# Windowed attention on 8 cores: V returns from DRAM into a zero-preset block matrix, and group statistics exchange raw records

## The chip, the cores and the metric

One Trainium2 chip, all 8 cores, one launch. The batch of 8192 images is cut into 8 equal parts, 1024 images per core, and the cores exchange nothing. The metric is the device time in microseconds of the slowest core.

## The reference

```python
x = x + conv(_gn(x))            # x: (8192, 9, 9, 64) float32; _gn: 32 groups of 2 channels, over 9x9x2
# conv(x):
qkv = einsum('bhwc,oc->bhwo', x, w_qkv)                 # 3 x 64 outputs, 4 heads of 16
win = qkv[:, ri[:, None, :, None], ri[None, :, None, :], :]   # 4x4 windows of 3x3 pixels, stride 2
attn = softmax(q @ k.T * 16 ** -0.5 + bias)             # 9 x 9 per window and head
out = attn @ v
canvas = zeros(b, 9, 9, 64).at[windows].add(out)        # overlapping windows are summed
h1 = canvas @ w1.T + b1                                 # 32 channels
h1 = gelu(layernorm(h1) * ln_g + ln_b)                  # exact gelu
return h1 @ w2.T + b2
```

## The kernel before

A core works through 64 steps of 16 images. A step is four groups of images on the partitions by four pairs (`PAIRS`) in the columns, and most work of a step comes in two halves, `j` = 0 and 1. Everything is float32.

The program is a software pipeline written out by hand. Each of the five engines has a function `iteration(t)` that lists, for t from 0 to 69, what it does and in which order: the group norm of step t, the projections and `mask_k` and `put_v` of step t - 1 (`LAG_PROJ`), scores, softmax and `get_v` of step t - 2 (`LAG_SCORE`), `turn_w` and `attend` of step t - 3 (`LAG_AV`), `put_o`, `get_o` and `sum_canvas` of step t - 4 (`LAG_PUT`), `hidden` and what follows of step t - 5 (`LAG_HID`), gelu, output and store of step t - 7. So within one iteration the engines work on up to eight steps, and an engine takes its list strictly in order. ScalarE runs gelu for two steps at once in every second iteration (L501), which costs it a table load there and another back to exp (L464).

Data changes its layout three times through SyncE's one queue of DMAs:
- `mask_k` (L249) writes four copies of K, one per head, into `kmask`.
- `put_v` (L260) writes V of a step, 120 partitions of 6 x 128 elements, to `v_scr` in DRAM in four DMAs; `get_v` (L273) reads windows of it back into `vc` in four DMAs of 32 partitions each. `widen_v` (L670) on VectorE then multiplies `vc` by a mask of the heads' parity into the block matrix `vd`, in which a partition (a key and one of two heads) holds zeros under the other head's columns.
- `put_o` (L282) writes the attention's output `att` to `o_scr`, and `get_o` (L289) reads it back as `canvas`; `sum_canvas` (L649) on VectorE adds overlapping windows, and `hidden` (L839) on TensorE reads the sum.

SyncE's order in an iteration is: `put_o`, `get_v`, `mask_k` 0, `load_x` (L235), `get_o`, `put_v`, `mask_k` 1, `store` (L241).

TensorE's order is: `turn_w` 0 (L803), `scores` 0 (L786), `turn_x` 0 (L740), `project_v` 0 (L765), `hidden`, `attend` 0 (L816), `turn_w` 1, `project_qk` 0 (L752), output, variance, `attend` 1, `turn_w` 2, `scores` 1, `turn_x` 1, `project_v` 1, `attend` 2, `turn_w` 3, `project_qk` 1, output, spread, `attend` 3. An `attend` is 16 products with 32 weight columns each from `vd`, written in turn to four groups of 32 output partitions; each product shows as two instructions. ScalarE copies each `turn_w` out of PSUM (`copy_w`, L474), each `attend` (`copy_av`, L484), Q, K and V (`copy_q` L440, `copy_k` L458, `copy_v` L450) and `hidden` (`copy_hid`, L494). TensorE also runs a few matmuls that nobody reads (`keep_awake`, L871) in the first and last iterations.

The group norm: a partition holds one channel, a group is two neighbouring partitions. VectorE takes bn_stats and bn_aggr per partition, exchanges mean and variance with the neighbour by a shuffle, and combines both in six small instructions (`group_var`, L589 to L606); GpSimd raises the variance to -1/2 (L347).

## Time and profile before

| | us |
|---|---|
| three runs, slowest core | 1294.71 median, 1293.02 to 1301.05 |
| profiled execution, span of the slowest core (core 5) | 1294.3 |
| spans of the eight cores | 1276.2 to 1294.3 |
| busy TensorE matmul, weight load | 1077.7 (83%), 852.6 (66%) |
| busy VectorE | 1160.8 (90%) |
| busy ScalarE | 1081.0 (84%) |
| busy GpSimd | 883.9 (68%) |
| DMA queue of SyncE, share of 16 engines | 58.7% |

The profile is of one execution. Its span is that of the slowest core, and the time of a run is that of the slowest core too, so both can be set side by side. DVE is VectorE, ACT ScalarE, POOL GpSimd, SPq the DMA queue that SyncE fills, PE the matmuls and PEld the weight loads of TensorE. L260 is line 260 of the kernel before.

### The profile page before, as it was taken

To read this page: it belongs to the slowest core of one execution; us is meant where nothing else is said; L and a number is where in the kernel's file an instruction comes from. 1 tells how busy PE (TensorE), PEld (TensorE's weight loads), DVE (VectorE), ACT (ScalarE), POOL (GpSimd) and SP (SyncE) were. 2 spreads that over 40 slices of the span, in tenths; PEclk is the share of its full clock that TensorE was granted. 3 is DMA by queue.
4 is the path that set the end of the run, shared out by engine and by line. 5 is a ranking of instruction groups with operands and counts; after the bars stand their busy time and mean duration, and the time that the engine had idled before them with its cause. 6 is when DMAs were issued, how large, how long until landed. Compare 5 with 4: busy or idle time off the path is not lost.

```text
span 1294.3 us, 55561 instructions; the slowest of 8 cores (1276.2 to 1294.3 us)
## 1 busy us (share of the span) xinstructions
PE 1077.7 (83%) x21524; PEld 852.6 (66%) x21524; DVE 1160.8 (90%) x3785; ACT 1081.0 (84%) x2242; POOL 883.9 (68%) x1165
## 2 busy tenths in 40 slices
PE   7778988888888888888988888888888888888876
PEld 7656766666666666666766666666666666666665
DVE  6888999999899999999989999899999999989852
ACT  4778888889888888889888889888888888889872
POOL 5567667667677667668668667667667667667742
PEclk9998889989899998899988989898999899899899
DMA  3465666666656566666666566565665565566553
GB/s 85 114 167 145 157 170 165 154 160 167 160 163 175 156 164 166 157 176 159 153 165 163 160 166 169 151 168 158 164 173 163 153 172 161 155 165 166 150 145 89
DMA packets 311865, 202.83 MB, mean 157 GB/s; under 512 B 106290, under 2 KB 303410, under 8 KB 311604
## 3 DMA queue, kind: packets, MB, share of 16 engines
q1 hardware_dynamic: 311604, 199.27, 58.7%
q8 instruction: 173, 2.83, 0.9%
q14 instruction: 88, 0.72, 0.2%
HBM read 93.01 MB, written 82.58 MB: 136 GB/s over the span
## 4 chain that ended last, share of the span: by engine, by line
DVE 27%; SPq 26%; PE 13%; DMA 13%; issue 11%; ACT 9%; POOL 0%; DVEq 0%; ACTq 0%
DMA canvas<-o_scr 12%; SPq L249 11%; SPq L235 5%; DVE canvas L649 4%; DVE prob L630 4%; SPq L260 4%; ACT turned L474 4%; PE ps L839 4%; PE ps L816 3%; PE ps L803 3%; SPq L273 3%; ACT L464 3%; DVE vd L670 2%; DVE top L623 2%; DVE gn_mean L595 2%
## 5 line engine op out<-in xcount | busy, mean ns | idle before, releaser
L474 ACT ACTIVATE turned<-ps 32x288 f32<-32x288 f32 x1024 | 428.9, 419 | 43.9 <-PE ps L803 22.7
L347 POOL TENSOR_TENSOR gn_rstd<-gn_var,minus_half 128x4 f32<-128x4 f32 x128 | 140.5, 1098 | 209.9 <-DVE gn_var L606 209.9
L373 POOL TENSOR_TENSOR wgt<-prob,total 128x144 f32<-128x144 f32 x512 | 248.5, 517 | 9.9 <-DVE total L640 9.9
L816 PE MATMUL ps<-turned,vd 128*32 128x72 f32 x8192 | 198.9, 241 | 59.7 <-ACT turned L474 56.2
L816 PEld LDWEIGHTS ps<-turned,vd 128*32 128x32 f32 x8192 | 150.5, 115 | 90.6 <-ACT turned L474 86.6
L630 DVE TENSOR_TENSOR prob<-score,top 128x288 f32<-128x288 f32 x256 | 191.9, 789 | 4.4
L803 PE MATMUL ps<-cst,wgt 128*128 128x128 f32 x1024 | 183.3, 306 | 0.0
L839 PE MATMUL ps<-canvas,w_bd 128*64 128x128 f32 (+2 forms) x1280 | 80.9, 281 | 94.0 <-DVE canvas L649 94.0
L765 PE MATMUL ps<-wv_s,xn 128*120 128x128 f32 x768 | 151.6, 334 | 5.3 <-issue 4.0
L440 ACT ACTIVATE qbd<-ps 64x480 f32<-64x480 f32 x256 | 150.2, 587 | 6.4
L387 POOL TENSOR_TENSOR ln_rstd<-ln_var,minus_half 108x12 f32<-108x12 f32 x64 | 145.2, 2268 | 9.7 <-DVE ln_var L659 9.7
L383 POOL TENSOR_TENSOR hid_sq<-hid 128x324 f32<-128x324 f32 x64 | 49.5, 774 | 146.7 <-ACT hid L494 146.7
L839 PEld LDWEIGHTS ps<-canvas,w_bd 128*64 128x64 f32 x1280 | 75.3, 166 | 106.4 <-DVE canvas L649 106.1
L765 PEld LDWEIGHTS ps<-wv_s,xn 128*120 128x120 f32 x768 | 137.4, 252 | 7.9 <-issue 7.6
L484 ACT ACTIVATE att<-ps 128x288 f32<-128x288 f32 x256 | 102.1, 399 | 47.0 <-PE ps L816 44.1
L786 PE MATMUL ps<-kmask,qbd 128*30 128x60 f32 x8192 | 139.7, 220 | 1.6 <-DMA kmask<-knat 1.6
L803 PEld LDWEIGHTS ps<-cst,wgt 128*128 128x128 f32 x1024 | 118.1, 151 | 30.7 <-issue 6.7
L357 POOL TENSOR_TENSOR xn<-xc,gn_rstd 128x180 f32<-128x180 f32 x256 | 126.1, 513 | 17.3 <-issue 0.4
L786 PEld LDWEIGHTS ps<-kmask,qbd 128*30 128x30 f32 x8192 | 119.6, 108 | 23.3 <-issue 23.2
L864 PE MATMUL ps<-w_s,act_hid 128*108 128x256 f32 x384 | 126.3, 439 | 4.6 <-DVE xres L687 2.4
L752 PE MATMUL ps<-xn,wqk_s 64*128 64x360 f32 x512 | 128.4, 582 | 1.0 <-ACT vnat L450 1.0
L864 PEld LDWEIGHTS ps<-w_s,act_hid 128*108 128x108 f32 x384 | 77.1, 233 | 76.8 <-issue 71.9
(59 smaller groups left out, 2045.9 us busy)
## 6 DMA issues: line engine op xcount, KB each, us to landing
o_scr<-att SPq DMA_DIRECT2D x128, 288.0 KB, 4.4
canvas<-o_scr SPq DMA_DIRECT2D x64, 576.0 KB, 5.2
vc<-v_scr SPq DMA_DIRECT2D x256, 128.0 KB, 3.8
kmask<-knat SPq DMA_DIRECT2D x512, 45.0 KB, 2.2
v_scr<-vnat SPq DMA_DIRECT2D x256, 90.0 KB, 3.4
xin<-in_x SPq DMA_DIRECT2D x192, 108.0 KB
out_y<-xres SPq DMA_DIRECT2D x64, 324.0 KB
cst<-in_consts SPq DMA_DIRECT2D x1, 131.0 KB, 3.3
```

The lines of the kernel that those rows point to most:

```text
L249: sp.dma_start(bass.AP(kmask[j], (h * HEADS + h) * QCOLS, [[HEADS * HEADS * QCOLS, 32], [1, QCOLS]]), bass.AP(knat[j], h * QCOLS, [[HEADS ...
L373: ins = nc.gpsimd.tensor_tensor(view(wgt[j], 0, P, w * PAIRS * P + 4 * w + hh, (BLOCK, 16), (10, 3), (2, 3)), view(prob[j], 0, P, hh * 18 ...
L387: nc.gpsimd.tensor_tensor(ln_rstd[0:PART, :], ln_var[0:PART, :], minus_half[0:PART, 0:PARTS * 4], ALU.pow).then_inc(ln_rstd_ready, 1)
L440: nc.scalar.activation(view(qbd[j], 64 * e, 64, e * UNIT, (8 * UNIT, 8), (2 * UNIT, 4), (1, UNIT)), view(ps, 64 * e, 64, QK[e], (GP // 2, ...
L474: ins = nc.scalar.activation(view(turned[r], n * BLOCK, BLOCK, n * NT, (TCOLS, 2), (BLOCKS * NT, 16), (1, NT)), view(ps, n * BLOCK, BLOCK, ...
L630: ins = nc.vector.tensor_tensor(view(prob[j], 0, P, w * NT, (18, 32), (3, 3), (1, 3)), view(score[j], 0, P, 2 * w, (UNIT, 32), (5, 3), (1, ...
L765: ins = nc.tensor.matmul(ps[0:VROWS, VK + n * P:VK + (n + 1) * P], view(xn[s % 2], 0, P, j * QCOLS + n, (VPARTS, VROWS)), wv_s[:, :], star ...
L786: ins = nc.tensor.matmul(view(ps, 32 * a, 2 * UNIT, to, (8 * UNIT, 2), (1, 2 * UNIT)), qbd[j][:, at:at + 2 * UNIT], view(kmask[j], 0, P, k ...
L803: ins = nc.tensor.transpose(ps[:, to:to + P], wgt[r // 2][:, at:at + P], order[w])
L816: ins = nc.tensor.matmul(view(ps, 64 * e + 32 * hp, 32, OB + a * 4 * NT, (16 * NT, 2), (1, 4 * NT)), vd[r // 2][:, at:at + 2 * HD], view(t ...
L839: ins = nc.tensor.matmul(view(ps, 64 * j, 64, HB + to, *pixels), w1_bd[:, :], view(canvas, 0, P, j * 64 + at, *windows), start=True, stop= ...
L864: ins = nc.tensor.matmul(ps[0:XROWS, to:to + YCOLS], view(act_hid[s % 2], 0, P, n, (XPARTS, XROWS)), w2_s[:, :], start=True, stop=True)
```

## The change

V takes another layout, so that it can go from DRAM straight into the block matrix:
- `project_v` multiplies per pair (4 products with 90 weight columns) and no longer per third of the rows (3 with 120), and orders the output channels so that the channels of two heads alternate in `vnat`.
- `copy_v` copies 90 partitions of 512 elements (before, 120 of 384).
- `put_v` is one DMA of 90 x 2 rows of 2 KB.
- `get_v` is eight DMAs. Each writes 16 partitions (16 keys) of `vd`, 4 runs of 1 KB, under the columns of one of two heads. The other columns are set to zero once, ahead of the loop, and never written. `vd` has two buffers by step; the wait that frees one is `av_done[3]`.
- `widen_v`, `vc` and the mask are gone. `attend` waits for `v_in` itself, and takes its 32 weight columns from `vd` with a step of 16 elements, where they lay side by side before. `weigh` writes the weights in the order that fits the new rows.

In the group norm the shuffle exchanges the six numbers of bn_stats and no longer mean and variance. bn_aggr then takes both partitions' records (12 numbers), and `group_var` is one addition; `centre` reads the mean from bn_aggr's output.

```diff
@@ -26,15 +26,15 @@
     NT = 9
     XPARTS, XROWS = 3, 108
     XCOLS = XPARTS * 4 * C
-    VPARTS, VROWS = 3, 120
     QCOLS = PAIRS * GP
     SCOLS = PAIRS * 2 * HEADS * UNIT
     ECOLS = PAIRS * 2 * HEADS * 2 * NT
     BLOCKS = 4
     BLOCK = 2 * (UNIT + 1)
-    VROW = IMGS * C
-    VRUN = 2 * 8 * HD
-    VPAIR = 8 * HD
+    VREST = 16
+    VRUN = VREST * HD
+    VPX = 2 * VRUN
+    KEYS = 16
     TCOLS = 2 * 4 * 2 * BLOCKS * NT
     HCOLS = PAIRS * PX
     PARTS, PART = 3, 108
...
@@ -51,7 +51,7 @@
     out_v = out.rearrange("(s m k) r c f -> s m (k r c) f", m=4, k=PAIRS).rearrange("s m (p n) f -> s p m (n f)", n=XPARTS)
 
 
-    v_scr = [nc.dram_tensor(f"v_scr{q}", [GP + 1, VROW], fp32, kind="Internal") for q in range(2)]
+    v_scr = [nc.dram_tensor(f"v_scr{q}", [2 * GP + 1, VPX], fp32, kind="Internal") for q in range(2)]
     o_scr = [nc.dram_tensor(f"o_scr{q}", [2, NT * C, NWIN], fp32, kind="Internal") for q in range(2)]
 
     ctx = ExitStack()
...
@@ -70,22 +70,17 @@
         xres = [sb(f"xres{q}", XCOLS) for q in range(RING)]
         xc = [sb(f"xc{j}", HCOLS) for j in range(2)]
         xn = [sb(f"xn{q}", 2 * QCOLS) for q in range(2)]
-        gn_st = sb("gn_st", 8 * 6)
+        gn_st = sb("gn_st", 8 * 2 * 6)
         gn_ag = sb("gn_ag", 8 * 2)
         gn_tick = sb("gn_tick", 1)
         nought = sb("nought", 1)
-        gn_other = sb("gn_other", 8 * 2)
-        gn_sum = sb("gn_sum", 8 * 2)
-        gn_mean = sb("gn_mean", 8)
-        gn_dev = sb("gn_dev", 8)
         gn_var = sb("gn_var", 8)
         gn_rstd = sb("gn_rstd", 8)
         qbd = [sb(f"qbd{j}", PAIRS * 8 * 2 * UNIT) for j in range(2)]
         knat = [sb(f"knat{j}", QCOLS) for j in range(2)]
         kmask = [sb(f"kmask{j}", HEADS * QCOLS) for j in range(2)]
-        vnat = [sb(f"vnat{q}", VPARTS * 2 * VPAIR) for q in range(2)]
-        vc = [sb(f"vc{q}", 4 * VRUN) for q in range(2)]
-        vd = [sb(f"vd{j}", 4 * 2 * 4 * 2 * HD) for j in range(2)]
+        vnat = [sb(f"vnat{q}", 2 * VPX) for q in range(2)]
+        vd = [sb(f"vd{q}", 4 * 2 * VRUN) for q in range(2)]
         score = [sb(f"score{j}", SCOLS) for j in range(2)]
         prob = [sb(f"prob{j}", ECOLS) for j in range(2)]
         top = [sb(f"top{j}", ECOLS // NT) for j in range(2)]
...
@@ -252,26 +240,26 @@
             def put_v(s):
                 q = s % 2
 
-                after(sp, v_in[q], landed(s - 2, BLOCKS))
+                after(sp, v_in[q], landed(s - 2, 2 * BLOCKS))
                 sp.wait_ge(v_copied[1], s + 1)
-                rows = VROWS // PAIRS
-                for k in range(PAIRS):
-                    dst = bass.AP(v_scr[q], k * VPAIR, [[VPARTS * VROW, rows], [VROW // 2, VPARTS * 2], [1, VPAIR]])
-                    sp.dma_start(dst, view(vnat[q], k * rows, rows, 0, (VPAIR, VPARTS * 2), (1, VPAIR))).then_inc(v_put[q], 16)
+                sp.dma_start(bass.AP(v_scr[q], 0, [[VPX, GP], [GP * VPX, 2], [1, VPX]]),
+                             view(vnat[q], 0, GP, 0, (VPX, 2), (1, VPX))).then_inc(v_put[q], 16)
 
             def get_v(s):
                 q = s % 2
 
-                after(sp, v_wide[1], s - 1)
-                sp.wait_ge(v_put[q], landed(s, PAIRS))
+                after(sp, av_done[3], s - 1)
+                sp.wait_ge(v_put[q], landed(s))
                 if s == 0:
                     sp.wait_ge(v_pad, 32)
+                    sp.wait_ge(v_zero, 2)
                 for kk in range(2):
                     for g in range(2):
-                        src = bass.AP(v_scr[q], g * 45 * VROW + kk * VRUN,
-                                      [[VROW // 2, BLOCK], [10 * VROW, 4], [1, VRUN]])
-                        sp.dma_start(view(vc[q], (kk * 2 + g) * BLOCK, BLOCK, 0, (VRUN, 4), (1, VRUN)),
-                                     src).then_inc(v_in[q], 16)
+                        for hh in range(2):
+                            src = bass.AP(v_scr[q], (kk * GP + g * (GP // 2)) * VPX + hh * VRUN,
+                                          [[VPX, KEYS], [10 * VPX, 4], [1, VRUN]])
+                            sp.dma_start(view(vd[q], (kk * 2 + g) * BLOCK + hh * KEYS, KEYS, hh * VRUN,
+                                              (VPX, 4), (1, VRUN)), src).then_inc(v_in[q], 16)
 
             def put_o(s):
                 q = s % 2
...
@@ -320,7 +308,7 @@
 
             sp.wait_ge(v_zero, 1)
             for q in range(2):
-                sp.dma_start(bass.AP(v_scr[q], GP * VROW, [[VROW, 1], [1, VROW]]), vc[0][0:1, :]).then_inc(v_pad, 16)
+                sp.dma_start(bass.AP(v_scr[q], 2 * GP * VPX, [[VPX, 1], [1, VPX]]), vd[0][0:1, 0:VPX]).then_inc(v_pad, 16)
             whole(iteration)
 
             for slot in range(RING):
...
@@ -371,7 +359,7 @@
                 for w in range(2):
                     for hh in range(2):
                         ins = nc.gpsimd.tensor_tensor(
-                            view(wgt[j], 0, P, w * PAIRS * P + 4 * w + hh, (BLOCK, 16), (10, 3), (2, 3)),
+                            view(wgt[j], 0, P, w * PAIRS * P + hh * KEYS + 2 * w, (BLOCK, 16), (5, 3), (1, 3)),
                             view(prob[j], 0, P, hh * 18 + w * NT, (36, 16), (3, 3), (1, 3)),
                             view(total[j], 0, P, hh * 2 + w, (4, 16), (0, 3), (0, 3)), ALU.mult)
                 ins.then_inc(weighted[j], 1)
...
@@ -446,9 +434,9 @@
                 act.wait_ge(v_done[j], s + 1)
                 if j == 0:
 
-                    after(act, v_put[q], landed(s - 2, PAIRS))
-                nc.scalar.activation(view(vnat[q], 0, VROWS, j * 2 * HD, (4 * HD, VPARTS * 4), (1, 2 * HD)),
-                                     view(ps, 0, VROWS, VK, (2 * HD, VPARTS * 4), (1, 2 * HD)), ACT.Copy).then_inc(v_copied[j], 1)
+                    after(act, v_put[q], landed(s - 2))
+                nc.scalar.activation(view(vnat[q], 0, GP, j * VREST // 2, (VREST, 4 * HD), (1, VREST // 2)),
+                                     view(ps, 0, GP, VK, (VREST // 2, 4 * HD), (1, VREST // 2)), ACT.Copy).then_inc(v_copied[j], 1)
 
             def copy_k(s, j):
                 act.wait_ge(qk_done[j], s + 1)
...
@@ -547,7 +535,8 @@
 
         @block.vector
         def _(dve):
-            nc.vector.memset(vc[0][0:1, :], 0.0).then_inc(v_zero, 1)
+            for q in range(2):
+                nc.vector.memset(vd[q][:, :], 0.0).then_inc(v_zero, 1)
 
             nc.vector.memset(ps[:, SC:SC + SCOLS], 0.0).then_inc(scores_zero, 1)
             for j in range(2):
...
@@ -571,46 +560,31 @@
 
                 dve.wait_ge(x_turned[j], s + 1)
                 for k in range(PAIRS):
-                    ins = nc.vector.bn_stats(gn_st[:, (4 * j + k) * 6:(4 * j + k + 1) * 6],
-                                             ps[:, XT + k * PX:XT + (k + 1) * PX])
+                    own = (4 * j + k) * 12
+                    ins = nc.vector.bn_stats(gn_st[:, own:own + 6], ps[:, XT + k * PX:XT + (k + 1) * PX])
                 ins.then_inc(gn_stat[j], 1)
                 dve.wait_ge(gn_stat[j], s + 1)
                 nc.vector.memset(gn_tick[:, :], 0.0)
+
+                nc.vector.stream_shuffle(view(gn_st, 0, P, 48 * j + 6, (12, PAIRS), (1, 6)),
+                                         view(gn_st, 0, P, 48 * j, (12, PAIRS), (1, 6)), neighbour).then_inc(gn_shuffled[j], 1)
+                dve.wait_ge(gn_shuffled[j], s + 1)
                 for k in range(PAIRS):
                     ins = nc.vector.bn_aggr(gn_ag[:, (4 * j + k) * 2:(4 * j + k + 1) * 2],
-                                            gn_st[:, (4 * j + k) * 6:(4 * j + k + 1) * 6])
+                                            gn_st[:, (4 * j + k) * 12:(4 * j + k + 1) * 12])
                 ins.then_inc(gn_agg[j], 1)
 
             def group_var(s, j):
-
-
-                at, both = slice(4 * j, 4 * j + 4), slice(8 * j, 8 * j + 8)
                 dve.wait_ge(gn_agg[j], s + 1)
-                nc.vector.stream_shuffle(gn_other[:, both], gn_ag[:, both], neighbour).then_inc(gn_shuffled[j], 1)
-                dve.wait_ge(gn_shuffled[j], s + 1)
-                nc.vector.tensor_tensor(gn_sum[:, both], gn_ag[:, both], gn_other[:, both], ALU.add).then_inc(gn_sum_ready[j], 1)
-                nc.vector.tensor_tensor(gn_dev[:, at], view(gn_ag, 0, P, 8 * j, (2, 4)), view(gn_other, 0, P, 8 * j, (2, 4)),
-                                        ALU.subtract).then_inc(gn_dev_ready[j], 1)
-                dve.wait_ge(gn_sum_ready[j], s + 1)
-                nc.vector.tensor_scalar(gn_mean[:, at], view(gn_sum, 0, P, 8 * j, (2, 4)), 0.5, None,
-                                        ALU.mult).then_inc(gn_mean_ready[j], 1)
 
                 after(dve, gn_rstd_ready[j], s)
-                nc.vector.tensor_scalar(gn_var[:, at], view(gn_sum, 0, P, 8 * j + 1, (2, 4)), 0.5, 1e-5, ALU.mult,
-                                        ALU.add).then_inc(gn_within_ready[j], 1)
-                dve.wait_ge(gn_dev_ready[j], s + 1)
-                nc.vector.scalar_tensor_tensor(gn_dev[:, at], gn_dev[:, at], 0.25, gn_dev[:, at], ALU.mult,
-                                               ALU.mult).then_inc(gn_sq_ready[j], 1)
-                dve.wait_ge(gn_sq_ready[j], s + 1)
-                dve.wait_ge(gn_within_ready[j], s + 1)
-                nc.vector.tensor_tensor(gn_var[:, at], gn_var[:, at], gn_dev[:, at], ALU.add).then_inc(gn_var_ready[j], 1)
+                nc.vector.tensor_scalar(gn_var[:, 4 * j:4 * j + 4], view(gn_ag, 0, P, 8 * j + 1, (2, 4)), 1e-5, None,
+                                        ALU.add).then_inc(gn_var_ready[j], 1)
 
             def centre(s, j):
-                dve.wait_ge(gn_mean_ready[j], s + 1)
-
                 after(dve, x_normed[j], s)
                 nc.vector.tensor_tensor(view(xc[j], 0, P, 0, (PX, PAIRS), (1, PX)), view(ps, 0, P, XT, (PX, PAIRS), (1, PX)),
-                                        view(gn_mean, 0, P, 4 * j, (1, PAIRS), (0, PX)), ALU.subtract).then_inc(x_centred[j], 1)
+                                        view(gn_ag, 0, P, 8 * j, (2, PAIRS), (0, PX)), ALU.subtract).then_inc(x_centred[j], 1)
 
             def shift(s, j):
 
...
@@ -658,19 +632,6 @@
                 dve.wait_ge(var_done, s + 1)
                 nc.vector.tensor_scalar(ln_var[0:PART, :], ps[0:PART, VAR_AT:VAR_AT + PARTS * 4], 1e-5, None,
                                         ALU.add).then_inc(ln_var_ready, 1)
-
-            def widen_v(s, j):
-
-                q = s % 2
-                if j == 0:
-                    dve.wait_ge(v_in[q], landed(s, BLOCKS))
-
-                after(dve, av_done[2 * j + 1], s)
-                for hh in range(2):
-                    ins = nc.vector.tensor_scalar(view(vd[j], 0, P, hh * HD, (4 * HD, 16), (2 * HD, 2), (1, HD)),
-                                                  view(vc[q], 0, P, j * 2 * HD, (4 * HD, 16), (HD, 2), (1, HD)),
-                                                  head_mask[:, hh:hh + 1], None, ALU.mult)
-                ins.then_inc(v_wide[j], 1)
 
             def scale_hid(s):
                 dve.wait_ge(ln_spread, s + 1)
...
@@ -761,10 +718,11 @@
 
                 after(pe, q_copied[1 - j][1], s + j)
                 after(pe, k_copied[1 - j], s + j)
-                for n in range(VPARTS):
-                    ins = nc.tensor.matmul(ps[0:VROWS, VK + n * P:VK + (n + 1) * P],
-                                           view(xn[s % 2], 0, P, j * QCOLS + n, (VPARTS, VROWS)), wv_s[:, :],
-                                           start=True, stop=True)
+                for k in range(PAIRS):
+                    kk, rr = divmod(k, 2)
+                    at = j * QCOLS + k * GP
+                    ins = nc.tensor.matmul(view(ps, 0, GP, VK + kk * 4 * C + rr * 4, (VREST // 2, 2 * HD), (1, 4)),
+                                           xn[s % 2][:, at:at + GP], wv_s[:, :], start=True, stop=True)
                 ins.then_inc(v_done[j], 1)
 
             def scores(s, j):
...
@@ -806,16 +764,16 @@
             def attend(s, r):
 
                 pe.wait_ge(w_copied[r], s + 1)
-                pe.wait_ge(v_wide[r // 2], s + 1)
+                pe.wait_ge(v_in[s % 2], landed(s, 2 * BLOCKS))
 
                 after(pe, av_copied[(r - 1) % 4], s if r == 0 else s + 1)
                 for a in range(4):
                     for hp in range(2):
                         for e in range(2):
-                            at = ((a * 4 + r % 2 * 2 + hp) * 2 + e) * 2 * HD
+                            at = a * VPX + r // 2 * 8 + r % 2 * 4 + hp * 2 + e
                             ins = nc.tensor.matmul(
                                 view(ps, 64 * e + 32 * hp, 32, OB + a * 4 * NT, (16 * NT, 2), (1, 4 * NT)),
-                                vd[r // 2][:, at:at + 2 * HD],
+                                view(vd[s % 2], 0, P, at, (VREST, 2 * HD)),
                                 view(turned[r], 0, P, ((hp * 4 + a) * 2 + e) * BLOCKS * NT, (NT, BLOCKS), (TCOLS, 2), (1, NT)),
                                 start=True, stop=True)
                 ins.then_inc(av_done[r], 1)
...
@@ -922,11 +880,11 @@
     w = np.asarray(L0_conv_w_qkv).reshape(3, HEADS, HD, C)
 
 
-    wqk, wv = np.zeros((2, C, 2, HD, HEADS), f32), np.zeros((2, C, 2, 2, 2, HD), f32)
+    wqk, wv = np.zeros((2, C, 2, HD, HEADS), f32), np.zeros((2, C, 2, HD, 2, 2), f32)
     for e in range(2):
         wqk[e, :, e] = w[0].transpose(2, 1, 0)
         wqk[e, :, 1 - e] = w[1].transpose(2, 1, 0)
-        wv[e, :, :, :, e] = w[2].reshape(2, 2, HD, C).transpose(3, 1, 0, 2)
+        wv[e, :, :, :, :, e] = w[2].reshape(2, 2, HD, C).transpose(3, 1, 2, 0)
 
 
     pos = np.asarray(L0_conv_pos_embedding)
```

## Rows read from the trace of the kernel before

**Rows 1.** The longest pieces of the chain that ended last: start, length, what

```profile
156.06 1.28 ACT L464
...
1165.70 1.28 ACT L464
```

**Rows 2.** Waits: who waited for whom, us in total, times, longest

```profile
PE ps L839 <- DVE canvas L649: 94.0, 62, 2.5
...
PE ps L816 <- ACT turned L474: 56.2, 70, 1.4
...
DVE canvas L649 <- DMA canvas<-o_scr: 31.8, 36, 2.1
```

**Rows 3.** The chain that ended last, 580 to 660 us

```profile
585.12 0.52 SPq L249
...
589.34 5.41 DMA canvas<-o_scr
...
594.78 0.74 DVE canvas L649 x2
...
613.75 0.60 DVE canvas L649 x2
...
615.27 1.66 PE ps L839 x20
...
623.85 0.52 SPq L249
...
641.52 0.44 SPq L273
```

**Rows 4.** Timeline of SyncE's queue: start, us, line, tiles, count

```profile
603.06 3.23 SPq L249 DMA_DIRECT2D kmask<-knat  x4
...
608.14 0.44 SPq L289 DMA_DIRECT2D canvas<-o_scr  x1
...
623.85 2.39 SPq L249 DMA_DIRECT2D kmask<-knat  x4
...
628.63 4.60 SPq L260 DMA_DIRECT2D v_scr<-vnat  x4
...
638.77 3.67 SPq L273 DMA_DIRECT2D vc<-v_scr  x4
642.49 3.28 SPq L249 DMA_DIRECT2D kmask<-knat  x4
```

**Rows 5.** Timeline of TensorE's matmuls, with the idle time before them in brackets

```profile
596.45 1.07 PE L839 MATMUL ps<-canvas,w_bd 128*64 128x128 f32 x20 [1.33 <-DVE canvas L649]
597.45 0.72 PE L816 MATMUL ps<-turned,vd 128*32 128x72 f32 x32
```

**Rows 6.** Windows between two ends of copy_k 0: stretch, length, busy (instructions), PEclk, DMA share

```profile
585.10:602.18 17.08, 14.11 (x269) 11.12 (x268) 16.26 (x55) 14.97 (x33) 11.70 (x16) 1.00 0.58 153
602.18:623.83 21.65, 18.11 (x356) 14.02 (x358) 21.07 (x65) 18.77 (x37) 15.88 (x22) 0.84 0.67 171
```

**Rows 7.** Groups by line and shape: busy us, mean ns, idle before

```profile
L765 PEld LDWEIGHTS ps<-wv_s,xn 128*120 128x120 f32 x768 | 137.4, 252 | 7.9 <-issue 7.6
...
L670 DVE TENSOR_SCALAR vd<-vc,cst 128x512 f32<-128x512 f32 x256 | 118.1, 502 | 0.0
...
L450 ACT ACTIVATE vnat<-ps 120x384 f32<-120x384 f32 x128 | 63.0, 492 | 22.6 <-PE ps L765 19.7
...
L846 PEld LDWEIGHTS ps<-cst,hid_sq 128*108 128x108 f32 x384 | 46.6, 176 | 6.8 <-POOL hid_sq L383 2.8 <-issue 1.5
```

**Rows 8.** Timeline of TensorE's weight loads

```profile
642.07 1.07 PEld L765 LDWEIGHTS ps<-wv_s,xn 128*120 128x120 f32 x6
```

**Rows 9.** Timeline of ScalarE in the gelu iteration

```profile
616.98 0.53 ACT L494 ACTIVATE hid<-ps,b_mid 128x324 f32<-128x324 f32 x1 [0.76 <-PE ps L839]
618.12 0.41 ACT L484 ACTIVATE att<-ps 128x288 f32<-128x288 f32 x1 [0.61 <-PE ps L816]
619.14 1.72 ACT L474 ACTIVATE turned<-ps 32x288 f32<-32x288 f32 x4 [0.60 <-PE ps L803]
```

12 lines of the change are left out of this document (removed).

## The prediction

> **What bounds the kernel now.** I read the chain that ended last first, and it has the same shape all the way: every second iteration it passes ScalarE's table load at L464, first at 156.06 us and last at 1165.70 us with 26 pairs of iterations between, so one pair takes (1165.70 - 156.06) / 26 = 38.83 us [rows 1]. The reader is to see a beat of two iterations, since gelu runs for two steps at once in every second iteration. I call that one the gelu iteration and the other the plain one.
>
> The list of waits says where TensorE stands still: 94.0 us, 62 times, ahead of `hidden` (L839), always for the canvas sum on VectorE; VectorE in turn waits for the canvas transfer only 36 times of 64, so in the rest the canvas lay there and VectorE came late [rows 2]. That looks like a VectorE bound kernel (90% busy over the span), and it is only half true. Followed inside one pair, the chain closes on itself once per iteration: SyncE issues `mask_k(.,0)` and `load_x`, then `get_o`; the canvas lands; VectorE sums it; TensorE runs `hidden`, `attend` 0, `turn_w` 1; ScalarE runs `copy_w` 1, exp, `copy_k` 0; and that releases the next `mask_k` [rows 3, 4]. In the plain iteration: 585.12 to 589.34 on SyncE = 4.22; landing to 594.78 = 5.44; sum and start of `hidden` at 596.45 [rows 5] = 1.67; to the end of `copy_k` at 602.18 [rows 6] = 5.73; together 17.06. But the next `mask_k` starts only at 603.06 [rows 4]: SyncE is 0.88 late, still issuing `get_v`. In the gelu iteration: 603.06 to `get_o` at 608.14 = 5.08 (0.86 more, the queue being pushed without a pause), to 613.75 = 5.61, to 615.27 = 1.52, to 623.85 = 8.58; together 20.79. The pair is 17.94 + 20.79 = 38.73, which is the mean pair within 0.1.
>
> SyncE itself needs 642.49 - 623.85 = 18.64 us for one iteration's issues when it never waits [rows 4], against a mean iteration of 19.4.
>
> **The change, part by part.** The sum goes against this execution's span, 1294.3 us; the median of the runs is 1294.7, so no offset is added.
>
> `widen_v` leaves VectorE: 256 instructions, 118.1 us, 1.85 per iteration [rows 7]. The group statistics lose five small instructions per half and keep shuffle (24 elements for 8), aggregate (12 for 6) and one scalar add. VectorE was busy 16.26 of 17.08 us in the plain iteration [rows 6]; after, it waits for the canvas each time. What this is worth is only its lateness: it started the sum at 613.75, and 5.44 after 608.14 the canvas would be there at 613.58, 0.17 in this pair. The canvas sum itself stays.
>
> `put_v` becomes one DMA for four: 4.60 us now [rows 4], one issue between the canvas load's 0.44 and a quarter of this, 1.15; I take 0.95, so SyncE gains 3.65. It lies behind `get_o`, so it shortens no step of the loop, only SyncE's own round. `get_v` becomes eight for four, and each issue counts. Four took 3.67 [rows 4], of which the third took 0.44 [rows 3]; the first two took about 1.35 each, pushed against the transfers of `put_o`. Four more cost 4 x 0.48 = 1.9 if the push depends on data (the same bytes), and 4 x 1.35 = 5.4 if on the number of DMAs. I take 1.9, nearest to the third and fourth. SyncE's round: 18.64 - 3.65 + 1.9 = 16.9. So it reaches `mask_k` before `copy_k` ends, the 0.88 goes, and after a pause the issue up to `get_o` takes 4.22 in both iterations instead of 4.22 and 5.08. `get_v`'s wait on `av_done` is already covered by `put_o`'s wait on `av_copied` of the same step, and `attend` needs the data an iteration later, so the wait moved from VectorE to TensorE hides nothing new.
>
> `project_v`: eight matmul instructions of 90 adjoining weight columns for six of 120 columns 12 bytes apart. Its loads are the slow kind: six take 1.07 us, (1.07 - 0.25) / 5 = 0.164 each [rows 8]. Eight at 0.11 to 0.164 give 0.9 to 1.3 against 1.07; taken as no change, ahead of `hidden`, where TensorE waits anyway. `weigh` writes other addresses, same elements: nothing.
>
> `copy_v`: 512 elements for 384, 492 ns now [rows 7]; between nothing and in proportion +0.16; taken +0.13, twice per iteration: +0.25 on ScalarE.
>
> `attend`: the weights now lie 64 bytes apart, 32 columns per load. Load at a step of 12 bytes: 252 ns for 120 columns, side by side: 176 ns for 108 [rows 7], and 0.164 / 120 = 1.4 ns a column held, so 44 ns for 32. Four matmul instructions to four column groups take (0.72 - 0.23) / 31 x 4 = 63 ns [rows 5]. If the four groups load side by side, 44 hides under 63: cost 0. If one after the other, 4 x 44 = 176: 8 x 0.113 = +0.9 per `attend`. Nothing excludes either; a gain is excluded, since the matmuls and not the loads set the 63. The nearest row is `hidden`, which streams most of its columns 512 bytes apart into two groups side by side: 20 instructions in 1.07 us, where 648 columns twice over at 2.4 GHz on two groups would be 0.27 and the last one's tail 0.2 to 0.3 more, plus the gaps of small pieces. Isolated reads cost something there, not a multiple. I take +0.1 per `attend`.
> The Trainium skill (Advanced Engine Details and Errata, SBUF Cachelines) has SBUF lines of 16 bytes, wants two hits on a line and names a penalty where each access is on another one. This speaks against this change: four fp32 columns share a line now and none will. The slow loads of [rows 8] agree with it; what it would give if all four groups shared the price is the first rival below.
>
> **Sum.** Plain: 17.06 + 0.1 = 17.16. Gelu: 4.22 + 5.44 + 1.52 + 8.58 + 0.1 = 19.86 by the loop. Now ask what is late next: ScalarE. Its gelu iteration takes 21.65 [rows 6], less the three waits that hang on the late `hidden`, 0.76 + 0.61 + 0.60 [rows 9], plus 0.25 = 19.93. Both together: 17.16 + 19.93 = 37.1; 38.73 - 37.1 = 1.6 per pair, 0.8 per iteration. The loop runs once for each of 64 steps: 64 x 0.8 = 51. Start: two memsets of 2048 columns stand for one of 1024 while the first x is loaded, taken at 0. 1294.3 - 51 = 1243 us. VectorE loses far more than that (over 118 us), and most of it becomes waiting.
>
> **The rivals.**
> First, `attend` becomes the bound (slower). If loads of the four groups take turns, each `attend` costs 0.9 more, 3.6 per iteration. TensorE was busy 14.11 and 18.11 in the pair [rows 6]: 32.2 + 7.2 = 39.4, plus 56.2 / 64 = 0.88 per iteration that it waits for ScalarE's turned weights [rows 2], 41.2 against 38.8: +1.2 x 64 = 1371 us. It sets the pair from +1.6 per iteration on, where 32.2 + 3.1 + 1.8 reaches 37.1, and the kernel is slower than before from +2.4. For: the slow loads. Against: `hidden`. Chance 0.14.
> Second, SyncE stays the brake. With 5.4 for the four extra issues its round is 18.64 - 3.65 + 5.4 = 20.4, over today's 19.4: 1294 + 64 x 1.0 = 1358. For: the two pushed issues. Against: the next two of the same kind at 0.44. Chance 0.05.
> Third, the SyncE gain doesn't come, since the push comes from the transfers (0.58 to 0.67 of the DMA engines busy [rows 6]) and stays: then about 0.9 per pair is left for VectorE's lateness and part of the 0.88, 1294 - 32 x 0.5 to 0.9 = 1265 to 1280, say 1273. Chance 0.16.
> The Trainium skill (SBUF — State Buffer, Door 1) has 16 partitions behind 4 DMA ports against 8 for 32: by its 104 and 189 GB/s the 512 KB of a `get_v` would take an estimated 4.9 us instead of 2.7; that works toward this third case. No row shows it yet.
> Fourth, ScalarE's other waits close as well and TensorE stays at 2.4 GHz in the gelu iteration (0.84 of full speed now [rows 6]): a pair of 36.2, 1294.3 - 32 x 2.6 = 1211. Chance 0.10.
>
> **How the numbers follow.** The main case has 0.55 (own range 1225 to 1262). Below it the fourth case, above it the third; the two slower ones, 0.19 together, lie beyond the range. Range 1205 to 1300. About 1% is what a measurement of this kernel can tell from none. Faster by over 1% (below 1282): main, fourth and nearly all of the third, with something off for costs that I haven't seen = 0.73; within 1%: 0.09; slower: 0.18.
>
> **What would show it.** VectorE's busy time down by 200 us or more, and its wait for the canvas up from 36 times toward 64. SyncE waiting for `copy_k` in nearly every iteration, `mask_k` to `get_o` at 4.2 in all. `get_v`'s eight issues in 5.6 us. `attend`'s 32 instructions still near 0.72 to 0.82 us; over 1.2 means the first rival. Pairs of table loads 37.1 us apart. The forecast fails if a loop that I took as slack closes: TensorE with slower loads, SyncE with more issues, or a canvas that lands later than 5.4 us.

## The result: 0.8% slower

| | kernel before | changed kernel |
|---|---|---|
| median of the runs, us | 1294.47 (1293.02 to 1301.05) | 1306.3 (1303.08 to 1307.59) |
| span of the profiled execution, slowest core, us | 1294.3 | 1301.3 |
| VectorE busy, us | 1160.8 | 927.1 |

The ratio is 1.0083, with a 95% interval of 1.0055 to 1.0111: slower, by a little, where 1243 us was forecast. VectorE is relieved of 234 us, as forecast, and none of it arrives.

The waits in the changed kernel (waiter, releaser: us in total, times, longest), first TensorE and VectorE, which answer to [rows 2]:

```profile
PE ps L797 <- DVE canvas L623: 84.3, 58, 4.2
PE ps L774 <- ACT turned L462: 60.6, 70, 1.4
PE ps L697 <- DMA xin<-in_x: 52.5, 38, 3.6
...
DVE canvas L623 <- DMA canvas<-o_scr: 143.3, 57, 6.3
```

VectorE now waits for the canvas transfer 57 times instead of 36 and 143.3 us instead of 31.8, and `hidden` (L797) waits nearly as long as before. The work left VectorE and became waiting there; the transfer is late. Part of that is the transfer itself. It takes longer from issue to landing (KB, median us), before and after:

```profile
canvas<-o_scr SPq DMA_DIRECT2D x64, 576.0 KB, 5.2
canvas<-o_scr SPq DMA_DIRECT2D x64, 576.0 KB, 5.6
```

It is also issued later, as the queue will show. `turn_x` (L697) waits for its x too. SyncE's own waits, before:

```profile
SPq L249 <- ACT knat L458: 63.1, 33, 3.4
```

and after:

```profile
SPq L237 <- ACT knat L446: 145.1, 78, 3.7
...
SPq L252 <- DMA v_scr<-vnat: 5.6, 8, 2.2
```

SyncE did gain time: it stands 82 us longer at `mask_k`. (L252 is `get_v`'s own wait for what `put_v` wrote; it stays small.) The time was gained in the wrong place, as the queue shows. SyncE in the changed kernel, one stretch out of a gelu iteration into a plain one (start, us):

```profile
634.19 0.44 SPq L277 DMA_DIRECT2D canvas<-o_scr  x1
634.73 0.39 SPq L245 DMA_DIRECT2D v_scr<-vnat  x1
637.43 2.33 SPq L237 DMA_DIRECT2D kmask<-knat  x4
639.86 0.53 SPq L229 DMA_DIRECT2D out_y<-xres  x1
640.43 2.30 SPq L270 DMA_DIRECT2D o_scr<-att  x2
642.83 6.36 SPq L261 DMA_DIRECT2D vd<-v_scr  x8
649.23 2.38 SPq L237 DMA_DIRECT2D kmask<-knat  x4
651.66 1.70 SPq L223 DMA_DIRECT2D xin<-in_x  x3
653.45 0.44 SPq L277 DMA_DIRECT2D canvas<-o_scr  x1
```

The two `copy_k` that these `mask_k` wait for, on ScalarE:

```profile
636.46 0.94 ACT L446 ACTIVATE knat<-ps 64x360 f32<-64x360 f32 x2
...
645.71 0.96 ACT L446 ACTIVATE knat<-ps 64x360 f32<-64x360 f32 x2
```

And the canvas sum and `hidden` that come out of that last `get_o`:

```profile
659.34 0.85 DVE L623 TENSOR_TENSOR canvas<-canvas 128x288 f32<-128x288 f32 x3 [3.20 <-DMA canvas<-o_scr]
```

```profile
660.25 1.66 PE L797 MATMUL ps<-canvas,w_bd 128*64 128x128 f32 x20 [2.61 <-DVE canvas L623]
```

The stretch reads as follows. `put_v` takes 0.39 us where it took 4.60 [rows 4]. SyncE is through at 635.12 and must then stand, since `mask_k(.,1)` copies what `copy_k` 1 writes, and that ends at 637.40. From there SyncE has to issue `mask_k(.,1)`, `store`, `put_o` and `get_v` before `mask_k(.,0)`: 637.40 to 649.23 = 11.8 us, of which `get_v` is 6.36 (3.67 before). ScalarE needs 637.40 to 646.67 = 9.3 for the same stretch. So `mask_k(.,0)` starts 2.56 us after `copy_k` 0, and with it come `load_x`, `get_o`, the canvas, VectorE's 3.20 of waiting and TensorE's 2.61.

**The loop, in means.** The same steps as in the prediction, as means over 54 iterations of the slowest core, each read from the starts and ends of those instructions; a row is the sum of a plain and a gelu iteration. Late: `mask_k(.,0)` behind the end of `copy_k` 0. Issue: to the start of `get_o`. Landing: to the start of the canvas sum (VectorE's own lateness is in it). Sum. Rest: to the end of the next `copy_k` 0. The last three columns are for the plain iteration: from `copy_k` 1 to `mask_k(.,0)` on SyncE, to `copy_k` 0 on ScalarE, and `get_v`. In the gelu iteration ScalarE needs 13.5 us for that stretch, since gelu lies in it, and SyncE waits for it: `mask_k(.,0)` is 0.03 us late there before and 0.15 after.

```
                        late issue landing  sum   rest   pair | SyncE ScalarE get_v
before                  1.17  9.59  11.03  2.77  14.27  38.84 | 10.66   9.51  3.72
after                   2.18  9.45  11.34  1.85  14.18  39.06 | 11.42   9.39  6.12
e1  get_v late          0.05  9.34  12.99  1.86  15.11  39.38 | 10.69  10.66  4.17
e2  get_v in four       0.22  9.46  11.45  2.11  14.28  37.53 |  9.57   9.38  3.51
e3  put_v in four       2.17  9.72  10.98  1.78  14.35  38.98 | 11.45   9.45  5.85
e4  statistics only     1.34  9.62  10.47  2.23  14.27  37.93 | 10.47   9.17  3.63
e5  before, get_v 8     4.68  9.40   9.96  1.86  15.03  40.94 | 13.92  10.77  5.94
e6  V only              2.03  9.28  11.31  2.10  14.32  39.05 | 11.49   9.49  5.97
e7  put 8, get 2        0.64  9.80  10.64  2.13  14.28  37.49 |  9.97   9.36  2.40
e8  e2, stride 1        0.33  9.49  11.33  2.13  14.25  37.53 |  9.74   9.43  3.48
e9  before, put_v 1     0.15  9.53  11.48  3.04  14.29  38.52 |  9.68   9.55  3.78
e10 e7, old statistics  0.68  9.92  10.71  2.41  13.83  37.52 |  9.91   9.27  2.58
e11 e7, get_v late      0.22 10.19  10.28  2.29  14.51  37.48 |  9.34   9.15  1.42
e12 before, get_v late  0.05  9.47  13.11  2.46  15.88  40.98 | 11.66  11.63  1.95
e13 before, 4 tiny      3.10  9.22  10.36  2.39  14.45  39.52 | 12.32   9.81  4.88
e14 before, x late      1.33  5.94  12.91  3.18  15.12  38.45 | 10.65   9.38  3.64
e15 after, x late       2.73  5.56  10.95  2.57  17.66  39.51 | 11.47   8.83  5.97
e16 e7, x late          1.39  5.89  11.09  2.98  16.25  37.61 |  9.97   8.60  2.61
e17 e7, x early         4.74  7.17   9.36  2.10  13.75  37.11 | 12.08   9.07  2.55
e18 after, x early      5.75  5.57  10.25  2.19  14.05  37.80 | 13.20   8.65  5.98
```

The five terms make up the pair within 0.05 in every row. Before to after: +1.01 of lateness and +0.31 of landing against -0.92 of the canvas sum and -0.23 in the other two; +0.2 a pair, and 32 pairs make 7 us, as the two spans have it. It is an account, not yet a cause: that needs the experiments.

### The profile page after: what moved, and what is told of

It is laid out like the page before. It is cut to its first block and busy times, and to the rows that moved or that the text cites. A ratio compares the mean times of both kernels' runs of the same rounds, so it can differ in the third digit from the quotient of the medians.

```text
span 1301.3 us, 55051 instructions; the slowest of 8 cores (1285.4 to 1301.3 us)
## 1 busy us (share of the span) xinstructions
PE 1071.6 (82%) x21780; PEld 852.5 (66%) x21780; DVE 927.1 (71%) x2890; ACT 1097.1 (84%) x2242; POOL 870.6 (67%) x1165
## 5 line engine op out<-in xcount | busy, mean ns | idle before, releaser
L774 PE MATMUL ps<-turned,vd 128*32 128x72 f32 x8192 | 211.9, 246 | 64.5 <-ACT turned L462 60.6
L361 POOL TENSOR_TENSOR wgt<-prob,total 128x144 f32<-128x144 f32 x512 | 235.5, 492 | 27.1 <-DVE total L614 26.8
L774 PEld LDWEIGHTS ps<-turned,vd 128*32 128x32 f32 x8192 | 170.7, 150 | 96.6 <-ACT turned L462 92.3
L371 POOL TENSOR_TENSOR hid_sq<-hid 128x324 f32<-128x324 f32 x64 | 54.7, 855 | 249.8 <-ACT hid L482 249.8
L335 POOL TENSOR_TENSOR gn_rstd<-gn_var,minus_half 128x4 f32<-128x4 f32 x128 | 129.6, 1012 | 80.7 <-DVE gn_var L581 73.9
L623 DVE TENSOR_TENSOR canvas<-canvas 128x288 f32<-128x288 f32 (+2 forms) x192 | 60.7, 369 | 143.4 <-DMA canvas<-o_scr 143.3
L797 PE MATMUL ps<-canvas,w_bd 128*64 128x128 f32 (+2 forms) x1280 | 79.1, 277 | 84.5 <-DVE canvas L623 84.3
L724 PE MATMUL ps<-wv_s,xn 128*90 128x128 f32 x1024 | 138.4, 279 | 8.1 <-issue 5.1
L744 PE MATMUL ps<-kmask,qbd 128*30 128x60 f32 x8192 | 140.9, 220 | 4.9 <-DMA kmask<-knat 2.8
L648 DVE TENSOR_TENSOR xres<-ps,xres 108x512 f32<-108x512 f32 (+1 forms) x128 | 70.7, 552 | 95.3 <-PE ps L822 95.1
L744 PEld LDWEIGHTS ps<-kmask,qbd 128*30 128x30 f32 x8192 | 120.6, 108 | 27.2 <-issue 26.9
L797 PEld LDWEIGHTS ps<-canvas,w_bd 128*64 128x64 f32 x1280 | 73.5, 162 | 98.8 <-DVE canvas L623 98.2
L393 POOL TENSOR_TENSOR xres<-xin,b_row 108x768 f32<-108x768 f32 x64 | 129.6, 2025 | 0.0
```

What stands on the lines that cost most here:

```text
L335: nc.gpsimd.tensor_tensor(gn_rstd[:, at], gn_var[:, at], minus_half[:, 0:4], ALU.pow).then_inc(gn_rstd_ready[j], 1)
L361: ins = nc.gpsimd.tensor_tensor(view(wgt[j], 0, P, w * PAIRS * P + hh * KEYS + 2 * w, (BLOCK, 16), (5, 3), (1, 3)), view(prob[j], 0, P, hh ...
L724: ins = nc.tensor.matmul(view(ps, 0, GP, VK + kk * 4 * C + rr * 4, (VREST // 2, 2 * HD), (1, 4)), xn[s % 2][:, at:at + GP], wv_s[:, :], st ...
L744: ins = nc.tensor.matmul(view(ps, 32 * a, 2 * UNIT, to, (8 * UNIT, 2), (1, 2 * UNIT)), qbd[j][:, at:at + 2 * UNIT], view(kmask[j], 0, P, k ...
L774: ins = nc.tensor.matmul(view(ps, 64 * e + 32 * hp, 32, OB + a * 4 * NT, (16 * NT, 2), (1, 4 * NT)), view(vd[s % 2], 0, P, at, (VREST, 2 * ...
L797: ins = nc.tensor.matmul(view(ps, 64 * j, 64, HB + to, *pixels), w1_bd[:, :], view(canvas, 0, P, j * 64 + at, *windows), start=True, stop= ...
```

## The experiments

Theory A: the extra issues of `get_v` lie between `copy_k` 1 and `mask_k(.,0)`, where SyncE is late, and `put_v`'s saving lies ahead of a wait. Against it stand two others: transfers land later (B), and ScalarE's larger `copy_v` costs it (C, 492 to 607 ns).

**e1: `get_v` behind `get_o`** (the `if runs(...)` lines are left out here and in e17).

```diff
                 put_o(t - LAG_PUT)
-                get_v(t - LAG_SCORE)
                 mask_k(t - LAG_PROJ, 0)
                 load_x(t + 1)
                 get_o(t - LAG_PUT)
+                get_v(t - LAG_SCORE)
```

> The changed kernel with one edit: SyncE issues get_v after get_o, no longer after put_o. Theory A (SyncE's stretch from the end of copy_k 1 to mask_k 0 is 11.4 us in the plain iteration where ScalarE needs 9.4, and the 6.1 us of get_v lie in it): the lateness of 2.0 us goes, mask_k 0 follows copy_k 0 within 0.1 us in both kinds of iteration, a pair of iterations takes about 37 us and the run 1235 to 1255 us. Theory B (the loop is slower because the canvas lands later, 5.7 for 5.5 us after get_o, with more small-port transfers in the queues): get_v's transfers then stand behind the canvas and not ahead of it, the canvas lands in 5.0 to 5.2 us, but mask_k 0 stays late; about 1280 us. Theory C (ScalarE's 0.25 us per iteration of longer copy_v): no change, 1300 us.

Measured 1314.46 us, ratio 1.0167 (1.013 to 1.0204). Missed. The lateness is gone (0.05), and landing takes 1.65 more and the rest 0.93 more. The rest grew at `attend` (L774), which now also stands where no engine is named (0.5 us in the changed kernel). It is V's transfer: read from starts and landings, `attend` 0 begins within 0.15 us of the landing of V's last piece in 25 of 54 iterations, where in the changed kernel V had lain there for 8.8 us or more. TensorE's wait:

```profile
PE ps L774 <- issue: 13.2, 19, 1.6
```

Its transfers (KB each, us from issue to landing):

```profile
canvas<-o_scr SPq DMA_DIRECT2D x64, 576.0 KB, 6.3
vd<-v_scr SPq DMA_DIRECT2D x512, 64.0 KB, 4.3
```

In the changed kernel they take 5.6 and 2.6. The canvas and V's pieces travel at the same time and slow each other. So where `get_v` is issued has two prices.

**e2: `get_v` in four.** Each transfer takes a block's 32 rows; both heads of a pair land in the first one's columns, so the second head's V is in the wrong place.

```diff
-                        for hh in range(2):
-                            src = bass.AP(..., [[VPX, KEYS], [10 * VPX, 4], [1, VRUN]])
+                        src = bass.AP(..., [[VPX // 2, BLOCK], [10 * VPX, 4], [1, VRUN]])
```

> The changed kernel with get_v as four DMAs of 32 partitions for eight of 16, at its old place, same bytes and same length of runs. It leaves out the placing of the second head's columns: all 32 partitions are written under the first head's columns, so attend multiplies values from the wrong places. Theory A (the number of issues on SyncE): get_v takes about 3.8 us for 5.9, mask_k 0 is late by 0.3 us for 1.95 in the plain iteration, and the run takes 1250 to 1270 us. Theory B (transfers; the number of ports behind 16 partitions): the canvas lands earlier by 0.2 to 0.4 us, and the lateness goes only as far as the issues are pushed less; 1275 to 1290. Theory C: 1300 us.

Measured 1254.11 us, ratio 0.9704 (0.968 to 0.9728). Same bytes, same place in the queue, four issues fewer: 52 us less. Lateness 0.22. This is theory A's range. `copy_v` is as long as in the changed kernel (606 ns), so theory C is out, and landing is no shorter (11.45 for 11.34), so theory B is too.

**e3: `put_v` in four** (four transfers of 45 rows for the one).

> The changed kernel with put_v as four DMAs (45 partitions by 2 KB) for one of 90 partitions, same bytes. Theory A: put_v takes 2 to 3.7 us for 0.5, mask_k 1 starts up to 1.4 us after copy_k 1 and no longer at once, and this adds to the lateness of mask_k 0 in the plain iteration: a pair longer by 1 to 1.5 us, 1320 to 1345 us. In the forecast's reading (the round of SyncE as a whole, with slack) and in theory C nothing changes: 1300 us. Theory B: unchanged or a little faster, since one DMA of 360 KB lands after 6.1 us and four may land earlier; 1295 to 1300.

Measured 1304.78 us, ratio 1.0099 (1.007 to 1.0127), the same as the changed kernel. The four took 2.1 to 2.2 us for 0.5. In the plain iteration nearly all of it went into the wait for `copy_k` 1 (`mask_k(.,1)` 0.16 us behind it for 0.03). In the gelu iteration `mask_k(.,1)` came 1.81 us behind for 0.44, and the wait for `copy_k` 0 took that up. The expectation, 1320 to 1345, missed; that time ahead of a wait costs nothing is theory A's own point, drawn further than I had drawn it.

**e4: the kernel before with the new statistics only.**

> The kernel before with the new group statistics alone (V as before). VectorE loses some 100 us of busy time. Theory A (VectorE was only late for the canvas sum by 0.2 to 0.3 us per iteration): 1275 to 1290 us. If VectorE's busy time had been the bound: 100 us of it are 1.5 us per iteration, 1200 to 1220 us.

Measured 1267.46 us, ratio 0.9806 (0.978 to 0.9831): better than expected. VectorE comes sooner to the canvas (landing -0.56, sum -0.54 a pair).

**e5: the kernel before with `get_v` in eight.**

```diff
-                        src = bass.AP(..., [[VROW // 2, BLOCK], ...])
+                        for n in range(2):
+                            src = bass.AP(... + n * 8 * VROW ..., [[VROW // 2, BLOCK // 2], ...])
```

> The kernel before with get_v cut into eight transfers of 16 partitions instead of four of 32: same bytes, same widening, same group statistics, only four more issues on SyncE. Theory A (SyncE's stretch from the end of copy_k 1 to mask_k 0): get_v takes 5.6 to 6.1 us instead of 3.7, mask_k 0 of the plain iterations starts about 3 us after copy_k 0 instead of 1.1, and the kernel takes 1320 to 1350 us (1.025 to 1.045 of the kernel before). Theory B (what counts is how fast the transfers land, not their issue): the bytes are the same and spread wider, 1285 to 1300 us.

Measured 1366.37 us, ratio 1.0563 (1.054 to 1.0586), more than expected. `get_v` takes 5.94 for 3.72, the lateness of a pair goes from 1.17 to 4.68, though landing is a full us shorter. The expectation had 3 us of lateness in the plain iteration, and there it is 3.15; another 1.53 comes in the gelu iteration, where SyncE now needs 15.65 against ScalarE's 14.1. Theory B is out here too: it wanted no change.

**e6: the V part alone** (the changed kernel with the old statistics).

> The changed kernel with the old group statistics: the V part of the change alone. Theory A: V alone costs what the changed kernel stands above the one with new statistics only (some 39 us), so 1320 to 1340 us, since a SyncE that is late does not hide VectorE's statistics at the end of the gelu iterations. Rival (the two parts overlap: with SyncE late, the statistics are hidden and their gain is gone): 1300 to 1312, the same as the changed kernel.

Measured 1307.58 us, ratio 1.0105 (1.0085 to 1.0126). The rival holds. Nothing of the 26 us of e4 is left once the canvas comes late.

**e7: the split turned round.** The scratch is laid out as the weights want it, with the windows' overlap written twice. `put_v` then needs eight transfers (15 rows each), `get_v` two of 64 partitions.

```diff
-                sp.dma_start(bass.AP(v_scr[q], 0, [[VPX, GP], [GP * VPX, 2], [1, VPX]]), ...)
+                for g in range(2):
+                    for a in range(4):
+                        sp.dma_start(bass.AP(v_scr[q], (g * KEYS * 4 + a) * VPX,
+                                     [[4 * VPX, UNIT], [2 * KEYS * 4 * VPX, 2], [1, VPX]]), ...)
...
+                for hh in range(2):
+                    src = bass.AP(v_scr[q], hh * VRUN, [[4 * VPX, 4 * KEYS], [VPX, 4], [1, VRUN]])
```

> The changed kernel with the split turned round: put_v writes eight transfers (for each half and window its 15 rows) into a scratch laid out as the weights want it, and get_v then needs two transfers of 64 partitions, one for each head of a pair. The issues move from the stretch behind copy_k 1, where SyncE is late, to the stretch ahead of mask_k 1, where it waited. Theory A: put_v takes 3.5 to 4 us and get_v 1.0 to 1.5; mask_k 1 starts 1 to 3 us after copy_k 1, mask_k 0 right after copy_k 0; 1235 to 1275 us. Theory B (the number or the bytes of transfers count, wherever they are issued): 1295 to 1320.

Measured 1253.2 us, ratio 0.9687 (0.9664 to 0.9709). Ten issues for V instead of nine, and 53 us less: the place decides. The same stretch of SyncE and ScalarE here:

```profile
618.86 2.58 SPq L237 DMA_DIRECT2D kmask<-knat  x4
621.53 0.53 SPq L229 DMA_DIRECT2D out_y<-xres  x1
622.11 1.58 SPq L270 DMA_DIRECT2D o_scr<-att  x2
623.79 2.57 SPq L261 DMA_DIRECT2D vd<-v_scr  x2
626.41 3.58 SPq L237 DMA_DIRECT2D kmask<-knat  x4
```

```profile
615.67 0.94 ACT L446 ACTIVATE knat<-ps 64x360 f32<-64x360 f32 x2
624.42 0.96 ACT L446 ACTIVATE knat<-ps 64x360 f32<-64x360 f32 x2
```

`mask_k(.,1)` now starts 2.25 us after `copy_k` 1, and that costs little; `mask_k(.,0)` starts 626.41 - 625.38 = 1.03 behind `copy_k` 0 instead of 2.56.

**e8: e2 with `attend`'s weights side by side** (wrong weights).

```diff
-                                view(vd[s % 2], 0, P, at, (VREST, 2 * HD)),
+                                vd[s % 2][:, at - at % (2 * HD):at - at % (2 * HD) + 2 * HD],
```

> The changed kernel with get_v as four transfers (as in e2_getv_four), and attend reads its 32 weights side by side instead of 16 elements apart (so it uses wrong weights; and, as in e2, the second head's V lies in the first one's columns): the price of the strided weight load by itself, in a kernel that SyncE does not hold. If the stride costs what its longer loads add up to (35 ns x 64 an iteration, on the path): 10 to 40 us below e2 (0.945 to 0.962 of the kernel before). If the loads hide beside the matmuls: 0.965 to 0.975 of the kernel before, as e2.

Measured 1250.27 us, ratio 0.9647 (0.962 to 0.9674), between the two expectations; the pair is that of e2, 37.53. It is 3.8 us below e2, so the stride costs at most a few us, and this run doesn't settle whether any. The loads themselves do get shorter, 114 ns for 149.

**e9: the kernel before with one of `put_v`'s four transfers** (`range(PAIRS if s < 2 else 1)`).

> The kernel before with put_v issuing one of its four transfers from the third step on (three quarters of V's scratch keep old values): the saving at put_v that the prediction counted, by itself, with the widening and the four get_v of before. Prediction's sum: about 2.8 us less on SyncE's round in every iteration, so some 1.2 to 1.5 us of each plain iteration and as much of each gelu one, 1200 to 1235 us. Theory A (mask_k 1 can't start before copy_k 1, so that only its lateness of 1.4 and 2.6 us goes, and the stretch from copy_k 1 to mask_k 0 stays 10 us against ScalarE's 9.4): mask_k 1 starts with copy_k 1, mask_k 0 is still 0.5 to 1 us behind copy_k 0 in plain iterations; 1255 to 1280 us.

Measured 1284.99 us, ratio 0.9932 (0.9915 to 0.995). The saving at `put_v` alone is worth 8 us, not the 58 to 93 that the forecast's sum gives for it, and not the 13 to 38 of theory A. Both missed, theory A by less. `put_v` takes 0.96 for 3.84 and the lateness falls by 1.02; but landing grows by 0.45 and the sum by 0.27. The canvas transfer is not slower (5.1 us); VectorE, with the widening, comes late to it: read from landings and starts, 1.29 us a pair behind the landing, where it was 0.44 in the kernel before and 0.05 in the changed one. So the saving ahead of the wait is not worth nothing, since it takes away `mask_k(.,1)`'s own lateness, but VectorE gives back most of that.

**e10: e7 with the old statistics.**

> e7_put_blocks with the old group statistics. In the kernel before the new ones gained 26 us (e4), in the changed kernel nothing (e6 against after). Theory A (their gain is hidden where SyncE is late): with get_v short again the gain is back, 1268 to 1285 us, so 15 to 30 above e7. Rival (with V unwidened VectorE has room enough, and the statistics are worth nothing any more): 1250 to 1260, as e7.

Measured 1258.38 us, ratio 0.9729 (0.9708 to 0.975), about 5 us above e7: in the rival's range, below theory A's. The statistics gain 26 us where VectorE also widens, nothing where the canvas is late, and a little here.

**e11: e7 with `get_v` behind `get_o`,** the move of e1 with two issues.

> e7_put_blocks with get_v issued behind get_o instead of ahead of mask_k 0: the move of e1, with two issues instead of eight. If e1 lost because attend 0 then waits for its V (it lands later than it is wanted): slower than e7 here too, by some 5 to 25 us, with waits of attend for the transfer. If e1 lost by its eight small transfers, which delayed put_v and mask_k 1 and the canvas behind them: 1240 to 1255, no slower than e7.

Measured 1256.75 us, ratio 0.9709 (0.9683 to 0.9735), 3.6 us above e7 with overlapping intervals: neither range is hit, and no loss is clear of the noise. **e12: the same move in the kernel before.**

> The kernel before with get_v issued behind get_o: the same move where VectorE's widening, and not attend, waits for V. If the wait of attend for V is what the move costs: here mask_k 0 gets 3.7 us earlier on SyncE, is no longer late, and the kernel takes 1260 to 1280. If what it costs is that put_v and mask_k 1 get later by the issues moved in front of them (mask_k 1 was already 1.4 and 2.6 us behind copy_k 1): 1290 to 1330.

Measured 1367.03 us, ratio 1.0566 (1.0541 to 1.0591), beyond both expectations. The move costs 74 us: landing +2.08, rest +1.61 a pair, and the transfers take this long:

```profile
canvas<-o_scr SPq DMA_DIRECT2D x64, 576.0 KB, 6.3
vc<-v_scr SPq DMA_DIRECT2D x256, 128.0 KB, 5.3
```

The canvas lands 1.1 us later each time than before, and that is the +2.08. For the rest there is another source, which the expectation overlooked: in this kernel `widen_v` 0 stands right behind the canvas sum in VectorE's list, so V is due sooner here than at `attend`. VectorE waits for it:

```profile
DVE vd L670 <- DMA vc<-v_scr: 43.3, 47, 2.7
```

In the kernel before it never did [rows 7]; V had landed 7 us or more ahead. The two were not tried apart. In e11, whose canvas lands in 5.0 us, no such loss shows, though `mask_k(.,1)` gets later there too (3.07 us behind `copy_k` 1 in the plain iteration, 1.60 in e7; in e12 3.35 for the 1.46 before), so the issues moved in front of it are not what costs. What remains is V's transfers behind the canvas, as four here and as two in e11; e11 also spreads each over 64 partitions and not 32, and why its two don't slow the canvas was not tried.

Two things were still open: the price of an issue without bytes, and whether the loop sets the period. **e13: the kernel before with four transfers of 16 bytes** (constants to a spare tile) among those of `get_v`.

> The kernel before with four more transfers of 16 bytes each among the four of get_v: four more issues in the same place as in e5, with no bytes to speak of, and V's own transfers as they were. Theory A (the issue on SyncE is what costs): get_v's stretch takes 5.2 to 6 us, mask_k 0 of the plain iterations 2.5 to 3.2 us behind copy_k 0; 1345 to 1375 us, as e5. Theory B (V's small transfers cost, by how they land or collide): 1293 to 1310, near the kernel before.

Measured 1318.66 us, ratio 1.0189 (1.0165 to 1.0213), between the theories. The stretch of `get_v` grows by 1.16, 4 x 0.54 for the new ones less what V's own get shorter (0.58 each for 0.87), lateness 3.10. So four bare issues make half of e5's growth of that stretch (2.22) and a third of its loss. I put the other part down to V's own transfers, which are cut in two in e5 and not here; that was not tried apart.

**e14, e15, e16: `load_x` behind `get_o`,** in the kernel before, the changed one and e7.

> The kernel before with load_x behind get_o: the three loads leave the loop (mask_k 0 to get_o 4.8 us becomes 3.3 to 3.6), SyncE's sum is the same, and nothing between copy_k 1 and mask_k 0 changes. If the loop of the prediction sets the period: it shortens by up to 1.3 us in each iteration, less what comes back as lateness of mask_k 0 (SyncE's round is 18.6 us, nearly all of it busy in the plain iteration): 1225 to 1280. If SyncE's whole round sets it: 1285 to 1300.

> The changed kernel with load_x behind get_o. Loop theory: 1.3 us less in each iteration, the lateness of mask_k 0 in the plain iteration kept at 2 us: 1225 to 1270. If SyncE's whole round sets the period: 1300 to 1312.

> e7_put_blocks with load_x behind get_o. Loop theory: the lateness stays near 0.6 us and the loop loses 1.3 us: 1170 to 1215. Rival: ScalarE (1090 us busy in e7) with its own order of work is the next bound and takes half of it back: 1215 to 1245.

Measured 1283.66 us, ratio 0.9928 (0.9912 to 0.9944); 1313.45, 1.0151 (1.0134 to 1.0168); 1253.94, 0.9698 (0.9682 to 0.9715). Issue fell by 3.6 to 3.9 us a pair and little came of it: 9 us in the kernel before, a loss of 7 in the changed one, nothing in e7. All three missed the loop theory's ranges. The first two lie within 2 us of the ranges for a period set by SyncE's whole round. But SyncE is not full: in e15 it stands 155.1 us at `mask_k` for `copy_k`, and e3 made its round 1.6 us longer at no cost. TensorE's waits in e15 say what closed instead:

```profile
PE ps L697 <- DMA xin<-in_x: 122.5, 55, 5.6
...
PE ps L797 <- DVE canvas L623: 6.2, 6, 3.0
```

`turn_x` waits 122.5 us for its x, where it was 52.5 (94.1 in e14, for 28.5 in the kernel before). Behind `mask_k(.,0)` hang two transfers that TensorE needs at about the same time; the canvas was only the later one. Moving one behind the other changes who is late (the rest column takes it).

**e17, e18: `load_x` ahead of `mask_k(.,0)`,** in e7 and the changed kernel.

```diff
+                load_x(t + 1)
                 mask_k(t - LAG_PROJ, 0)
-                load_x(t + 1)
                 get_o(t - LAG_PUT)
```

> e7_put_blocks with load_x issued ahead of mask_k 0. Two limbs (canvas and x, both behind mask_k 0): in the gelu iterations SyncE's wait of 1.7 us for copy_k 0 hides the loads, so that get_o comes 1.3 us sooner behind copy_k 0 and x some 3 us sooner; in the plain ones mask_k 0 is later by 1.3 us, get_o as before. 1205 to 1240 us, canvas and x both with shorter waits. Rival (scores 0 then waits for its kmask, or ScalarE is the bound at 1253): 1245 to 1275.

> The changed kernel with load_x issued ahead of mask_k 0. Two limbs: the same gain in the gelu iterations (1.3 us, less what the plain iteration, whose mask_k 0 is already 2 us late and gets 1.3 later, gives back), the waits for x gone: 1265 to 1295 us. Rival (kmask late: scores 0 waits): 1300 to 1330.

Measured 1239.71 us, ratio 0.9579 (0.9551 to 0.9606), and 1263.3, 0.978 (0.9752 to 0.9808). With x sooner and the canvas no later, the period does move: 14 us below e7, 43 below the changed kernel. TensorE in e17:

```profile
PE ps L797 <- DVE canvas L623: 61.5, 53, 2.4
PE ps L744 <- DMA kmask<-knat: 34.1, 33, 2.5
```

The waits for x are gone, `scores` (L744) waits for its mask instead. The size came as expected, not its split: late and issue together fall by only 0.3 in e18 and rise in e17; landing falls by 1.1 in e18 and 1.3 in e17 (there the canvas transfer takes 4.4 us for 5.2). The canvas no longer follows three loads of x; that this is the reason was not tried by itself. e17 is the fastest kernel here, 4% under the kernel before; it leaves nothing of the computation out.

**One more rival, the clock.** TensorE's granted clock moves with the times: 0.94 in the kernel before and the changed one, 0.97 in e2, 0.98 in e17, 0.90 in e12. It does not make them: in one execution of e7 one die showed 0.88 and the other 0.97, and their cores took 1235 to 1249 us and 1230 to 1250.

## Why the prediction was wrong

**The step that failed** is "SyncE's round: 18.64 - 3.65 + 1.9 = 16.9. So it reaches `mask_k` before `copy_k` ends, the 0.88 goes". Each of the two sizes was near: `put_v` took 0.49 (0.95 forecast), `get_v` 2.0 (gelu) and 2.4 (plain) more (1.9 forecast, eight in 5.7 to 6.1). Adding them up over a round was the mistake. A round holds two waits, for `copy_k` 1 and for `copy_k` 0, and a saving ahead of the first doesn't pass it, but for the 1.46 us (plain) and 2.58 us (gelu) by which `mask_k(.,1)` was late. The cost lies behind it, and in the plain iteration it is paid in full at `mask_k(.,0)`; in the gelu one ScalarE's 13.5 us leave room for it. The check to make was one subtraction: from `copy_k` 1 SyncE needed 10.66 against ScalarE's 9.51, and with +2.4 - 1.4 that is 11.6 (measured 11.42). The 0.88 was to go to 0; its mean went from 1.15 to 2.03. e2, e5 and e7 show this one by one, e9 that the saving alone gives 8 us.

**The 0.86 of pushes**, "4.22 in both iterations": issue stayed at 9.45 of 9.59 a pair. The 4.22 came from one pair; the means of the kernel before were 4.7 (plain) and 4.9 (gelu), and no kernel with `load_x` there has less than 9.2 a pair. The third rival had this part right.

**The landing, "5.44 after 608.14 the canvas would be there"**, was 11.34 a pair, 5.67 each, with VectorE waiting. Of the kernel before's 11.03 a pair, 0.44 was VectorE coming late, in the changed kernel 0.05; what was gained there the slower transfer took back (5.6 us for 5.2). With `put_v` in four (e3) it takes 5.4, so the one large `put_v` right behind the canvas has a part in it. **The canvas sum "stays"**: it fell by 0.92 a pair, and this is what kept the loss small.

Before and after:

```profile
L649 DVE TENSOR_TENSOR canvas<-canvas 128x288 f32<-128x288 f32 x64 | 37.9, 592 | 31.8 <-DMA canvas<-o_scr 31.8
L623 DVE TENSOR_TENSOR canvas<-canvas 128x288 f32<-128x288 f32 x64 | 30.9, 483 | 143.4 <-DMA canvas<-o_scr 143.3
```

The same add takes 483 ns for 592. e5, with all of the old VectorE work, has 1.86 as well, and e9 and e14, where VectorE comes late most, have 3.04 and 3.18; so it goes with VectorE's waiting, not with its load. The cause is open.

**What held.** VectorE's busy time fell by over 200, and `attend` didn't become the bound as in the first rival. Groups of the changed kernel, beside [rows 7]:

```profile
L774 PE MATMUL ps<-turned,vd 128*32 128x72 f32 x8192 | 211.9, 246 | 64.5 <-ACT turned L462 60.6 <-issue 0.5
L774 PEld LDWEIGHTS ps<-turned,vd 128*32 128x32 f32 x8192 | 170.7, 150 | 96.6 <-ACT turned L462 92.3 <-issue 1.3
...
L724 PEld LDWEIGHTS ps<-wv_s,xn 128*90 128x90 f32 x1024 | 120.0, 162 | 10.9 <-issue 10.6
L438 ACT ACTIVATE vnat<-ps 90x512 f32<-90x512 f32 x128 | 77.7, 607 | 26.7 <-PE ps L724 24.0
```

The strided loads take 150 ns for 115 and the matmuls 246 for 241: the price that I weighed is there, and it stays beside the matmuls. Eight weight loads of `project_v` at 162 ns stand for six at 252; in the sum 120.0 us for 137.4, a little less, where I took no change. `copy_v` takes 607 ns, +0.12 (0.13 taken). The second rival, SyncE as the brake, named the right engine with the wrong condition: the round never filled, its second part did.

The Trainium skill (SBUF — State Buffer, Door 1) ties 16 partitions to half the ports of 32; by its figures the estimate was 4.9 us for the bytes of a `get_v`. The 5.7 to 6.1 us measured are another thing, the time that SyncE needs to issue the eight. No run here shows the ports' share: a piece of 64 KB lands in 2.6 us, one of 128 KB in 3.8, and since V lies there 8.8 us before `attend` 0 at the least, its travel held nothing up. The issues cost without bytes as well: e13's of 16 bytes take 0.54 each in the mean, and 8 x 0.54 = 4.3.

Taken without its lateness, the forecast's loop looks near: 37.1 a pair forecast, 37.5 in e2 and e7. That is in part luck. In e2 issue is 9.46 where 8.44 was forecast and landing 11.45 where it was 10.88, while sum and rest together are 16.39 where the forecast's steps make 17.7.

## What to carry to other kernels

Don't add an in-order queue's savings and costs over a whole round. Cut the round at the queue's waits and make one sum for each piece, since time saved ahead of a wait is lost there beyond the lateness at that wait, and time added behind it is paid. Where the work of one transfer can be cut either at its writing or at its reading, put the many issues into the piece that waits.

Before moving a late transfer ahead, list everything that hangs on the same release: the next one may be as late as the first (e14 to e16).

## What the runs showed of the hardware

What an issue holds SyncE's queue for goes by its place more than by its bytes. Right behind `put_o` the first two of `get_v` took 1.35 and 1.20 us with 128 KB each and 1.26 and 1.10 with 64 KB; the later ones took about 0.5 either way. Of e13's transfers of 16 bytes the one in second place took 1.06 and the others 0.37 in the mean. Issued behind `get_o`, 64 KB took 0.47 (e1) and 128 KB also 0.47 (e12).

V's transfers issued right behind the canvas went with a slower landing of it, 6.3 us for 5.2 as four (e12) and 6.3 for 5.6 as eight (e1), and not as two (5.0 for 5.2 in e7, e11).
